# Pairwise products of fields: the last tile cut into 8, 8, 8, 7, 1 fields, its last store cut into sixteen transfers

### What does this kernel compute?

```python
x = inputs.reshape(-1, F, D)                     # F = 32, D = 64
xt = jnp.transpose(x, (0, 2, 1))
had = jnp.einsum('bhd,bmd->bhmd', xt, xt)
had = had.reshape(B, F, D, D)
iu, ju = jnp.triu_indices(D, k=1)
V = had[:, :, iu, ju]
return V.reshape(B, -1)                          # 2048 x 64512, 528.48 MB
```

### Which lines change?

The last tile is cut into units of 8, 8, 8, 7 and 1 fields where it had four of 8. The last unit, one field of 8,064 bytes a row, is stored by sixteen transfers, of 15, 14, 13, ..., 8, 8, 7, ..., 2, 1 rows, one behind the other on SyncE's queue. The amount of data written is as before. The wait at the end counts these transfers.

```diff
+LAST_GROUPS = (8, 8, 8, 7, 1)
+
+LAST_PARTS = (15, 14, 13, 12, 11, 10, 9, 8, 8, 7, 6, 5, 4, 3, 2, 1)
...
+    first_plan, last_plan = groups(FIRST_GROUPS), groups(LAST_GROUPS)
+    plan = groups([GROUP] * (F // GROUP))
...
+    last_parts = list(accumulate(LAST_PARTS))
+    assert last_parts[-1] == P
...
+    def units(t):
+        return first_plan if t == 0 else last_plan if t == TILES - 1 else plan
...
-                for n, fields in enumerate(first_plan if t == 0 else plan):
+                for n, fields in enumerate(units(t)):
...
-                    store(t, fields, c % BUFFERS)
-            total = first_unit(TILES)
+                    if c < total - 1:
+                        store(t, fields, c % BUFFERS)
+            (f0, f1), buffer = last_plan[-1], (total - 1) % BUFFERS
+            for p0, p1 in zip([0] + last_parts, last_parts):
+                sp.dma_start(out_tiles[TILES - 1][p0:p1, f0 * PAIRS:f1 * PAIRS],
+                             products[buffer][p0:p1, 0:(f1 - f0) * PAIRS]).then_inc(unit_stored[buffer], 16)
             for b in range(BUFFERS):
-                sp.wait_ge(unit_stored[b], 16 * len(range(b, total, BUFFERS)))
+                transfers = len(range(b, total - 1, BUFFERS)) + (len(LAST_PARTS) if b == buffer else 0)
+                sp.wait_ge(unit_stored[b], 16 * transfers)
```

More of the change, by code:

```diff
@@ L1 @@
 from contextlib import ExitStack
+from itertools import accumulate
 import concourse.bass as bass
@@ L49, in build, with groups @@
     assert F == D and out_dram.shape[1] == F * PAIRS
[L51 to L56, removed]
+    def groups(sizes):
+        ends = list(accumulate(sizes))
+        assert ends[-1] == F
+        return [(end - k, end) for end, k in zip(ends, sizes)]
+    first_plan, last_plan = groups(FIRST_GROUPS), groups(LAST_GROUPS)
+    plan = groups([GROUP] * (F // GROUP))
     UNITS, FIRST_UNITS = len(plan), len(first_plan)
+    last_parts = list(accumulate(LAST_PARTS))
+    assert last_parts[-1] == P
     upper = interleaved((0, D // 2 + 1), (D // 2 + 1, D))
     lower = interleaved((D, D + D // 2 + 1), (D + D // 2 + 1, ROWS))
+    def units(t):
+        return first_plan if t == 0 else last_plan if t == TILES - 1 else plan
     def first_unit(t):
         return 0 if t == 0 else FIRST_UNITS + (t - 1) * UNITS
+    total = first_unit(TILES - 1) + len(last_plan)
     x_tiles = x_dram.rearrange("(t p) f two d -> t p (f two d)", p=P)
```

### Where does the old version spend its time?

The page is one execution under the profiler, slowest core; times in us unless marked ns, Lnnn a source line. Parts: engine busy times, 40 slices in busy tenths (PEclk is TensorE's granted clock), DMA queues, the critical chain, the costliest instruction groups (busy, mean ns, idle before and its releaser), DMA issues.

```text
span 1272.0 us, 2471 instructions
## 1 busy us (share of the span) xinstructions
DVE 895.8 (70%) x1107; ACT 32.2 (3%) x34; POOL 730.9 (57%) x1110
## 2 busy tenths in 40 slices
DVE  6766858768586675866866866866866866866862
ACT  1000000000000000000000000000000000000000
POOL 6564746647466473655655654655655654755651
DMA  9999999999999999999999999999999999999998
GB/s 381 448 425 437 432 441 424 438 433 428 419 430 430 439 422 423 428 424 446 428 424 444 430 424 422 448 428 422 449 426 424 448 426 425 448 424 426 449 422 365
DMA packets 11684, 545.43 MB, mean 429 GB/s; under 512 B 1296, under 2 KB 1296, under 8 KB 1296
## 3 DMA queue, kind: packets, MB, share of 16 engines
q1 hardware_dynamic: 9360, 528.49, 96.2%
q10 hardware_dynamic: 2304, 16.78, 3.2%
HBM read 16.78 MB, written 528.48 MB: 429 GB/s over the span
## 4 chain that ended last, share of the span: by engine, by line
DMA 62%; DVE 36%; ACTq 0%; issue 0%; ACT 0%; DVEq 0%
DMA out_dram<-products 62%; DVE products L129 36%; ACTq L94 0%; ACT even_twice L101 0%; ACT even_twice L100 0%; DVEq L68 0%; ACT warm L107 0%; ACT L107 0%; DVEq L138 0%
## 5 line engine op out<-in xcount | busy, mean ns | idle before, releaser
L129 DVE TENSOR_TENSOR products<-even_twice,even_odd 128x976 f32<-128x976 f32 (+18 forms) x1105 | 895.7, 887 | 351.0 <-DMA out_dram<-products 342.5
L154 POOL TENSOR_TENSOR products<-even_odd 128x112 f32<-128x112 f32 (+17 forms) x1105 | 730.5, 707 | 513.7 <-DMA out_dram<-products 508.8
L100 ACT COPY even_twice<-even_odd 128x992 f32<-128x992 f32 x16 | 15.8, 988 | 1058.8 <-DVE products L129 1058.8
L101 ACT COPY even_twice<-even_odd 128x1024 f32<-128x1024 f32 x16 | 16.1, 1009 | 0.0
L107 ACT ACT_TABLE_LOAD x1 | 1.3, 1283 | 6.0 <-issue 6.0
L132 DVE MEMSET even_twice<- 128x32 f32 x2 | 0.1, 85 | 0.8 <-PEq L197 0.8
L156 POOL MEMSET even_odd<- 128x80 f32 x1 | 0.2, 165 | 0.3 <-POOLq L197 0.3
L197 POOL MEMSET const-float32-0.0<- 128x1 f32 x1 | 0.1, 98 | 0.2 <-issue 0.2
L107 ACT COPY warm<-even_odd 128x8 f32<-128x8 f32 x1 | 0.2, 197 | 0.0
L197 POOL MEMSET const-uint8-127<- 128x1 uint8 x1 | 0.1, 102 | 0.0
L197 POOL MEMSET const-bfloat16-1.0<- 128x1 bf16 x1 | 0.1, 101 | 0.0
## 6 DMA issues: line engine op xcount, KB each, us to landing
out_dram<-products SPq DMA_DIRECT2D x63, 8064.0 KB, 24.0
even_odd<-x_dram ACTq DMA_DIRECT2D x16, 1024.0 KB, 25.4
out_dram<-products SPq DMA_DIRECT2D x1, 6048.0 KB, 21.3
out_dram<-products SPq DMA_DIRECT2D x1, 2016.0 KB, 12.7
```

The costliest lines, as they stand in the source:

```text
L100: nc.scalar.copy(twice[:, :, 0:D - 1], even[:, :, 1:D]).then_inc(even_doubled, 1)
L101: nc.scalar.copy(twice[:, :, D - 1:W], even).then_inc(even_doubled, 1)
L129: return nc.vector.tensor_tensor(place(buffer, k, i, m), first, second, MULT)
L154: return nc.gpsimd.tensor_tensor(place(buffer, k, i, m), first, second, MULT)
```

### How fast was the old version?

| what | value |
|---|---|
| time, median of 3 runs | 1271.4 us (1271.17 to 1271.62) |
| the profiled execution's own time | 1273.87 us |
| its span in the profile | 1272.0 us |
| VectorE busy | 895.8 us, 70% |
| GpSimd busy | 730.9 us, 57% |
| mean rate of the DMA engines over the span | 429 GB/s |
| chain that ended last | 62% transfers into out_dram, 36% VectorE products |
| store of one 8-field unit, issue to landing (median) | 24.0 us |

### What was expected?

DMA engines bound the kernel; perfect levelling would give 2.6 us, but uneven dealing leaves the first engine 2.7 us behind the majority and signals add tenths, leaving about 0.4 us gain: 1271.0 us, range 1269.3 to 1273.5.

### Did it help?

Change in run time: +0.37%.

The changed kernel takes 1277.14 us (median of 6 runs, 1275.34 to 1278.82), beside 1271.62 us (1271.17 to 1273.44) for the kernel before in the same session. The ratio is 1.0037, with a 95% interval of 1.0026 to 1.0047: slower by 4.7 us, between 3.3 and 6.0. The profiled execution took 1278.82 us with a span of 1277.0 us, 5.0 us more than the span before; it was the slowest of the six.

What follows compares the result with a forecast made beforehand.

Steps and rivals of the forecast that it cites:

- The bound: Whole kernel: DMA engines busy 96.2% and 3.2% of the span; with the same bytes, only uneven stopping can be won.
- levelling: End of the kernel: most engines stop about 3 us before the slowest; evening them perfectly gives some 2.6 us, 0.2%.
- The majority: End of the kernel: most engines stop about 3 us ahead of the slowest; the seven-field store drains until about 1263 to 1266.
- the compute of the one-field unit: Last unit on GpSimd: about 3.4 us, 2.3 fixed and 1.1 a field, not showing in the time.
- dealt the last unit's rows: Last unit: row i to engine i, so the first engine gets 16 rows, 5.1 us for 2.35, the last none.
- a high number: Last unit: if today's slowest engine is high-numbered, it gets few rows and ends 0.7 us behind the majority.
- costs its engines a stall: Short transfers at the end: each might stall its engines, ending 3 us later, about 1274.5; slower by over 0.2% had 0.16.
- its strongest way to slower: End: late engine has a low number, or short transfers stall engines; 3 us later, about 1274.5; slower overall had 0.16.
- Sixteen issues: SyncE's issuing of the last unit: 0.52 us each, 8.4 us in all, done by 1265 and not showing.

Runs made afterwards that it cites:

- all four arrangements measured: Sixteen transfers of 15 to 1 rows: as changed 1277.14 us; rows 8 apart 1276.85; every second one issued by ScalarE 1278.61; rows 8 apart and ScalarE issuing together 1276.20.
- both edits: Changed kernel with each short transfer's rows 8 apart and every second transfer issued by ScalarE: 1276.20 us, ratio 1.0028 to the kernel before.

### Why was the prediction wrong?

**The measured cause.** The forecast was 1271.0 us, with a range of 1269.3 to 1273.5. The change made the kernel slower by 4.7 us (ratio 1.0037, 1.0026 to 1.0047) because its sixteen short transfers load a DMA engine that is already last. In the kernel before, one of the sixteen engines ended its last packet 3.4 us after most others (1271.26 against 1267.8 to 1267.9), and in the changed kernel one was as late when the short transfers began. While they ran, its last two packets of the seven-field store (56,448 bytes each) took 3.25 and 4.23 us in place of 2.09 each: 3.3 us later. Then it had thirteen 8 KB rows of the last unit, from 1271.87 to 1276.19, 4.3 us, in place of the eight rows that an even store gives it, 2.4 us: another 1.9 us. Together 5.2 us; from the last packet's end before (1271.26) to the last row's end after (1276.19) it is 4.9, and the spans differ by 5.0. These packets are those of one execution, the slowest of six.

**What shows it.** With the cut into 7 and 1 fields kept and the last unit stored by one transfer of 128 rows, the late engine's last seven-field packet took 2.08 us and the time was that of before (ratio 0.9996, 0.9987 to 1.0005). With eight transfers of sixteen neighbouring rows, so that dealing is even but transfers are short, the last packet took 4.68 us and the time was 2.0 us above before (0.8 to 3.3). With the uneven sixteen transfers it was 3.6 to 7.0 us above in all four arrangements measured.

**What was right.** The bound: the same bytes on busy engines, so that only the unevenness at the end can be won. It was read a little short: from the ends of the sixteen engines' last packets before, levelling would be worth 3.0 us and not 2.6 (an estimate from that trace). The majority did finish early, and the compute of the one-field unit (3.4 us forecast, 3.58 us on GpSimd) was right.

**The step that failed.** The prediction dealt the last unit's rows with the most to the first engine and the fewest to the last, let the slowest engine be "a high number", and so had it end 0.7 us behind the majority. Nothing in the profile before said so. The late engine got thirteen of at most sixteen rows, which by that same dealing makes it the fourth from the low end: the change gave it five rows more than an even store, 1.9 us, where it should have had fewer. The larger term, 3.3 us of slowed packets, was named only as an alternative ("costs its engines a stall") and stood at nothing in the sum. The prediction gave either of them as its strongest way to slower, with 1274.5 us; the measured 1277.1 us is beyond that because both came together.

**The second miss: issuing.** Sixteen issues were priced at 0.52 us, from ten loads at the start of the kernel, and were to be over by 1265. They took 17.6 us, until 1273.7. This did not set the time here: with half of them issued by ScalarE, all were over by 1264.9, and the kernel took 1278.6 us, no better, though in that run ScalarE's rows also ran among the packets of the seven-field store and did not wait behind it. But it was a second limit close behind. With each transfer's rows 8 apart the late packet took only 2.58 us, the last issue (1273.7) set the end, and the time stayed at 1276.85 us. With both edits it came to 1276.2 us, 3.6 us above before, which the intervals do not tell apart from the changed kernel's 4.7: one seven-field packet still took 4.80 us, and the last row ended 4.5 us after the last such packet.

**What stays open.** Why short transfers slow some long packets and not others. Not every late engine is slowed: with eight transfers of neighbouring rows, two late engines began their last packets 0.15 us apart, and one took 4.68 us and the other 2.13. Neighbouring rows are not needed (4.76 us with rows 8 apart in eight transfers). With all short rows read from the low half of the partitions one packet was slowed by 1.85 us, with the high half one engine by 2.4 us, while other late engines in the same traces were not; which engine was slowed in each is not known, so this speaks neither for nor against competition between engines for the partitions that they read. With every second group of four partitions left out in both halves the slowest packet took 2.77 us, which speaks for such competition, from one execution. Why an issue takes 1.1 us here (17.6 us for sixteen) and 0.5 us at the start no run shows.

### What carries over to other kernels?

Before the last work is dealt unevenly among engines, find out which engine is late, not only by how much: the wrong sign here cost 1.9 us where the whole unevenness was worth 3. Ask also what the levelling work does to transfers that are still running, since short transfers behind long ones can lengthen those: here that cost 3.3 us, more than there was to win. Price an issue from a place with the same queue ahead of it and transfers of the same kind.

### What did the runs show of the hardware?

- An issue on one queue took 332 ns for a store of 128 rows, but 1.0 to 1.5 us each in the median for short transfers sent one behind the other while the seven-field store was running; sixteen rows on sixteen engines were no quicker (median 1.21 us) than fewer (1.08 us). Two queues issue side by side at that pace (1.21 and 1.28 us).
- An 8 KB row takes 0.305 us undisturbed. Sixteen rows read at once took 0.63 us in the median when they lay 4 partitions apart in the low half, 0.3 to 0.65 us for most of the first ones when they lay 8 apart, and 1.2 to 2.2 us for most of the first ones when they lay side by side. The Trainium skill's page "SBUF — State Buffer" (section "Door 1: The DMA port swizzle") says that a group of four neighbouring partitions shares a port; by it sixteen neighbours come out through four ports and rows 8 apart through eight. Two and four rows of 0.305 us to a port are 0.6 and 1.2 us, which agrees with 0.63 us and with the lower end for neighbours. By the same section the low and the high 64 partitions have different ports; that a late packet was slowed with rows from either half does not follow from it, unless the slowed engine was another one in each execution, which the traces leave open.
- Two long packets of late engines, in flight beside the same short rows, took 4.68 and 2.13 us: the slowing falls on some engines and not on others.
- In the kernel before, one engine ended its last long packet 3.4 us behind the majority and two others 1.4 and 1.9 us; with one store of 128 rows at the end two were late, by 3.1 and 3.4 us (1266.27 and 1266.60 against some 1263.2). Which engines they are no row names.
- With half of the short transfers on a second queue, their rows ran among the long packets of the first from 1257.93 on; behind the store on the same queue the first ran at 1265.09.
